# Attention block with adaptive layer norm: group 0's projections from scaled weights, and modulation rows in PSUM

## What was changed

In group 0 the weights are scaled before they are multiplied. The scales are loaded, spread over all partitions, one 256 KB tile for each of the six projections. VectorE makes (code - 8) x scale, ScalarE copies the high part, and GpSimd (first two) or VectorE (other four) subtracts to get the low part. Three matmuls instead of two are then done for each block of rows, all four blocks add up in one bank, and nothing is combined afterwards. VectorE reads the bank twice, times the sine table and times the cosine table; GpSimd only adds. Silu is computed on a 128x4 tile; TensorE spreads it into a bank, from which it is copied to SBUF for the first modulation, and read directly for the second and third. The scheduler's costs and all of its preferences are new, so the order changes in every group. Groups 1 to 7 compute as before.

```diff
+FIRST_ITEMS = [("project", j, KT * c + KT - 1) for j in range(PROJ) for c in range(2)] + ITEMS[2 * KT * PROJ:]
...
+def low_on_pool(j):
+
+    return j < 2
...
+    for i, (kind, j, u) in enumerate(FIRST_ITEMS):
+        room = [reader(*FIRST_ITEMS[i - RING])] if i >= RING else []
+        if kind == "scores":
+            names = work[0, "scores", j, u][2]
+            names[:] = room + [x for x in names if x[1] not in ("combine", "first_part", "max")]
+            continue
+        c = u // KT
+        for kt in range(KT):
+            names = [(0, "w_low", j, 0), (0, ("x_low_a", "x_low_b")[c], kt, 0)] + room * (kt == 0)
+            work[0, "project", j, KT * c + kt] = ("pe", 0.69, names, 0.0)
+            if kt:
+                del work[0, "combine", j, KT * c + kt]
+        whole = (0, "project", j, KT * c + KT - 1)
+        if j == PROJ - 1:
+            work[0, "first_part", j, KT * c] = ("act", 0.49, [whole, (0, "rot_low", j - 3, c)], 0.0)
+            work[0, "turn_v", c, 0] = (*work[0, "turn_v", c, 0][0:2], [(0, "first_part", j, KT * c)], 0.0)
+            continue
+        del work[0, "first_part", j, KT * c]
+        room = (0, "rot_low", j - 3, c) if j >= 3 else (0, "w_scaled", PROJ - 1, 1) if j == 2 else whole
+        work[0, "rotate", j, c] = ("dve", 0.68, [whole, (0, "swap", j - 1, c) if j else (0, "turn_x", ST - 1, 0)], ROPE_ARRIVAL)
+        work[0, "cosine", j, c] = ("dve", 0.68, [(0, "rotate", j, c), room], 0.0)
+        work[0, "rot_sum", j, c] = ("pool", 1.27, [(0, "swap", j, c), (0, "cosine", j, c)], 0.0)
...
+    also(0, ("out", 0, 1), ("columns", 2, KT - 1))
...
-NEAR, LATE, SETTLE = 0.45, 0.085, 41.4
-PREFERENCE, LEAD = 34.8, 4.5
...
+NEAR, LATE, SETTLE = 0.45, 0.085, 27.4
+PREFERENCE, LEAD = 22.6, 5.8
...
-        c_row, silu_row = prob_13[:, 0:H], prob_13[:, H:2 * H]
+        silu_row = prob_13[:, 0:H]
+        w_scaled = [prob_13[:, H * (i + 1):H * (i + 2)] for i in range(3)] + [prob_64[:, 4 * CH:5 * CH], part_b[:, :], prob_13[:, H:2 * H]]
+        w_scaled = [w.rearrange("p (k n) -> p k n", k=KT) for w in w_scaled]
+        w_first_lo = [half_[:, :, :, :].rearrange("p a h q -> p a (h q)")[:, :, 0:GC] for half_ in (ctx_hi, ctx_lo)]
...
+                if j == PROJ - 1:
+                    sp.wait_ge(w_first_hi, 1)
+                    sp.wait_ge(w_first_lo_a, 1)
+                sp.dma_start(w_scaled[j].rearrange("p k n -> p (k n)"), first_s[j:j + 1, :].to_broadcast([P, KT * P])).then_inc(code_loaded[j], 16)
...
-            def first_group_codes(j, part):
+            def first_low(j):
 
                 cols = slice(j * HD, (j + 1) * HD)
-                pool.wait_ge(code_loaded[j], 32)
-                pool.tensor_scalar(w_hi[:, 2 * part:2 * part + 2, cols], codes_in[part][:, :, cols], -ZERO, 1.0,
-                                   ALU.add, ALU.mult).then_inc(codes_first, 1)
+                pool.wait_ge(w_first_hi, j + 1)
+                for i in range(2):
+                    kts = slice(2 * i, 2 * i + 2)
+                    ins = pool.tensor_tensor(w_first_lo[i][:, :, cols], w_scaled[j][:, kts, :], f32(w_hi[:, kts, cols]), ALU.subtract)
+                ins.then_inc(w_first_lo_a, 1)
...
-                pool.tensor_tensor(a, a, cos_s[:, cols], ALU.mult).then_inc(rot_cos, 1)
-                pool.wait_ge(rot_cos, rope(n, i))
+                if n:
+                    pool.tensor_tensor(a, a, cos_s[:, cols], ALU.mult).then_inc(rot_cos, 1)
+                    pool.wait_ge(rot_cos, rope(n - 1, i))
+                else:
+                    pool.wait_ge(first_cos, i + 1)
                 pool.tensor_tensor(a, a, rot_b[i % 2], ALU.add).then_inc(rot_sum, 1)
...
+            def first_high(j):
+
+                act.wait_ge(codes_first, 2 * j + 2)
+                copy(w_hi[:, :, j * HD:(j + 1) * HD], w_scaled[j], w_first_hi)
...
+                if n == 0:
+                    copy(proj_ring[j % 3][:, cols], first_project_at(j, c), first_done)
+                    return
...
+                silu_link(dve.tensor_scalar(e, e, 1.0, None, ALU.add))
+                silu_link(dve.reciprocal(e, e))
+                silu_link(dve.tensor_tensor(small[:, 16:20], x, e, ALU.mult))
+
+            def scaled(j, part):
+
+                cols, kts = slice(j * HD, (j + 1) * HD), slice(2 * part, 2 * part + 2)
+                if part == 0:
+                    dve.wait_ge(code_loaded[j], 48)
+                dve.scalar_tensor_tensor(w_scaled[j][:, kts, :], codes_in[part][:, :, cols], -ZERO, w_scaled[j][:, kts, :],
+                                         ALU.add, ALU.mult).then_inc(codes_first, 1)
+
+            def first_low(j):
+
+                cols = slice(j * HD, (j + 1) * HD)
+                dve.wait_ge(w_first_hi, j + 1)
+                for i in range(2):
+                    kts = slice(2 * i, 2 * i + 2)
+                    ins = dve.tensor_tensor(w_first_lo[i][:, :, cols], w_scaled[j][:, kts, :], f32(w_hi[:, kts, cols]), ALU.subtract)
+                ins.then_inc(w_first_lo_b, 1)
+
+            def first_rotated(j, c, dst, table, done):
+
+                scale = 1.0 if j == 0 else SCALE
+                dve.scalar_tensor_tensor(dst, first_project_at(j, c), scale, table[:, c * CH:(c + 1) * CH], ALU.mult, ALU.mult).then_inc(done, 1)
+
+            def first_rotate(j, c):
+
+                i = 2 * j + c
+                if i == 0:
+                    dve.wait_ge(rope_loaded, 32)
+                    dve.wait_ge(ln_turned, ln(ST - 1, 0))
+                if i >= 2:
+                    dve.wait_ge(rot_swapped, rope(0, i) - 2)
+                dve.wait_ge(slot_filled, slot_item(0, "project", j, KT * c))
+                first_rotated(j, c, rot_p[i % 2], sin_s, rot_mul)
+
+            def cosine(j, c):
+
+                if j >= 3:
+                    dve.wait_ge(rot_lo, rope(0, 2 * (j - 3) + c))
+                elif j == 2:
+                    dve.wait_ge(codes_first, 2 * PROJ)
+                first_rotated(j, c, proj_ring[j % 3][:, c * CH:(c + 1) * CH], cos_s, first_cos)
 
             def columns(b, c):
 
+                dve.wait_ge(*((silu_ps, 2) if b else (silu_copied, 1)))
                 dve.wait_ge(mod_loaded[c], 16 * (b + 1))
+                silu = out_ps[1][:, :] if b else silu_row
                 for v in range(2):
-                    ins = dve.tensor_tensor_reduce(out=mod_w[c][:, v, :], in0=mod_w[c][:, v, :], in1=silu_row, scale=1.0,
+                    ins = dve.tensor_tensor_reduce(out=mod_w[c][:, v, :], in0=silu, in1=mod_w[c][:, v, :], scale=1.0,
                                                    scalar=float(b < 2 and v), op0=ALU.mult, op1=ALU.add,
                                                    accum_out=mod_col[:, 2 * b + v, c:c + 1])
                 ins.then_inc(mod_cols_done, 1)
...
+            def silu_rows(i):
+
+                if i == 0:
+                    pe.wait_ge(silu_chain, 3)
+                else:
+                    pe.wait_ge(h_lo_done, KT)
+                for kt in range(KT):
+                    mm = pe.matmul(out_ps[1][:, kt * P:(kt + 1) * P], small[:, 16 + kt:17 + kt].to_broadcast([P, P]), ident[:, :],
+                                   start=True, stop=True)
+                mm.then_inc(silu_ps, 1)
...
+            def first_projection(j, u):
+
+                c, kt = u // KT, u % KT
+                if kt == 0:
+                    first_free_bank(2 * j + c)
+                    pe.wait_ge(*((w_first_lo_a, j + 1) if low_on_pool(j) else (w_first_lo_b, j - 1)))
+                if j == 0:
+                    pe.wait_ge((x_lo_done, h_lo_done)[c], kt + 1)
+                mm = product(first_project_at(j, c), (w_hi[:, kt, j * HD:(j + 1) * HD], w_first_lo[kt // 2][:, kt % 2, j * HD:(j + 1) * HD]),
+                             (h_hi[:, kt, c * CH:(c + 1) * CH], h_lo[:, kt, c * CH:(c + 1) * CH]), kt == 0, kt == KT - 1)
+                if kt == KT - 1:
+                    mm.then_inc(slot_filled, 1)
...
```

More of the change, by code:

```diff
@@ L124, in group_tasks @@
         j, c = i // 2, i % 2
-        work.add("dve", 0.95, "rotate", j, c, [("combine", j, KT * c + KT - 1, 0), ("swap", j - 1, c, 0) if j else ("turn", ORDER[0], ORDER[0], 1)])
+        work.add("dve", 1.05, "rotate", j, c, [("combine", j, KT * c + KT - 1, 0), ("swap", j - 1, c, 0) if j else ("turn", ORDER[0], ORDER[0], 1)])
         work.add("act", 1.29, "swap", j, c, [("rotate", j, c, 0)] + [("rot_sum", j - 1, c, 0)] * (j >= 1))
@@ L169, in group_tasks @@
     return work
-EARLY = ("scales", "codes", "project", "first_part", "combine", "rotate", "swap", "rot_sum", "rot_high", "rot_low", "turn_v",
+EARLY = ("scales", "codes", "project", "first_part", "combine", "rotate", "cosine", "swap", "rot_sum", "rot_high", "rot_low", "turn_v",
          "v_high", "v_low")
@@ L246, in program_tasks @@
     first_layernorm_tasks(table)
-    table.add("act", 0.6, "silu_exp", 0, 0, (), 3.0)
-    table.add("dve", 2.0, "silu", 0, 0, [("silu_exp", 0, 0, 0)])
+    table.add("act", 0.3, "silu_exp", 0, 0, (), 2.5)
```

(108 more changed lines are left out.)

75 lines of the change are left out of this document (37 added, 38 removed), and 9 rows, old and new, of the table TILE_FAVOUR.

## What the kernel has to compute

```python
# x: 1024 x 512; 32 query heads, 8 key and value heads, head size 128
mod = (silu(c) @ wmod).reshape(1, 6, 1, -1)        # shift, scale, gate, twice
h = layernorm(x) * (1 + ca) + sa
def dequant_matmul(x, qw, scales):                  # scales: one row for each 128 input rows
    return x @ ((qw - 8.0) * repeat(scales, 128, axis=0))
q, k, v = (dequant_matmul(h, qw, s) for q, k, v)    # 512 -> 4096, 1024, 1024
q, k = apply_rope(q, cos, sin), apply_rope(k, cos, sin)   # x * cos + rotate_half(x) * sin
attn = softmax(causal(q @ k.T / sqrt(128)))
x = x + ga * dequant_matmul(attn @ v, qw_o, scales_o)
h = layernorm(x) * (1 + cb) + sb
x = x + gb * ffn(h)        # dense 512 x 512, bias, and two of eight low-rank experts
```

## Baseline

| | us |
|---|---|
| median of 3 runs | 1028.13 (1028.08 to 1028.33) |
| the profiled execution, its own time | 1027.31 |
| its span in the profile | 1025.5 |
| PE busy | 949.2 (93%) |
| DVE (VectorE) busy | 922.8 (90%) |
| POOL (GpSimd) busy | 790.0 (77%) |
| ACT (ScalarE) busy | 737.6 (72%) |
| mean granted clock | 0.968 |

### One profiled run, no edit

How to read it: one execution, slowest core, us unless ns; L and a number is a source line. 1 busy time by engine, 2 the same in 40 slices (tenths; PEclk the granted TensorE clock), 3 DMA queues, 4 the chain that set the end, 5 groups by cost and what they waited for, 6 DMA issues and landing times.

```text
span 1025.5 us, 17445 instructions
## 1 busy us (share of the span) xinstructions
PE 949.2 (93%) x5316; PEld 788.9 (77%) x5316; DVE 922.8 (90%) x2146; ACT 737.6 (72%) x1535; POOL 790.0 (77%) x757
## 2 busy tenths in 40 slices
PE   3667999999999999999999999999999999999798
PEld 2335887789778987788778977898778868897576
DVE  8998889989999899988998899989998899898654
ACT  2454778787887788777878788778877777777541
POOL 5696559966899679967997689967996799667850
PEclk8567999999999999999999999999999999999899
DMA  9400200012000210011000200021001101201002
GB/s 321 139 21 11 73 12 1 1 25 70 11 1 12 65 31 1 1 52 53 1 2 22 70 14 2 11 59 36 1 1 52 32 1 41 71 24 53 23 0 82
DMA packets 20156, 38.41 MB, mean 37 GB/s; under 512 B 3160, under 2 KB 6624, under 8 KB 20064
## 3 DMA queue, kind: packets, MB, share of 16 engines
q1 hardware_dynamic: 20064, 37.30, 11.6%
HBM read 35.20 MB, written 2.10 MB: 36 GB/s over the span
## 4 chain that ended last, share of the span: by engine, by line
PE 47%; DVE 25%; POOL 12%; issue 12%; ACT 4%; DMA 0%; DVEq 0%; ACTq 0%; POOLq 0%
PE bank L1550 8%; DVE proj_f L1262 7%; PE bank L1453 5%; PE bank L1455 5%; PE bank L1454 5%; PE ring L1514 4%; DVE prob L1275 4%; PE ring L1534 4%; PE ring L1536 4%; PE ring L1535 4%; POOL acc L937 4%; PE bank L1571 3%; PE bank L1572 3%; DVE prob L1325 3%; POOL proj_f L903 3%
## 5 line engine op out<-in xcount | busy, mean ns | idle before, releaser
L944 POOL TENSOR_SCALAR prob<-prob,inv_sum 128x1024 f32<-128x1024 f32 (+7 forms) x256 | 193.8, 765 | 131.8 <-DVE inv_sum L1286 130.5
L1086 ACT ACTIVATE prob<-prob,neg_max 128x1024 f32<-128x1024 f32 (+7 forms) x256 | 197.6, 773 | 63.6 <-DVE neg_max L1325 62.5
L1514 PE MATMUL ring<-h_hi,w_hi 128*128 128x512 f32 x384 | 172.7, 450 | 47.2 <-DVE w_f L1262 25.3
L1332 DVE TENSOR_TENSOR pt_lo<-bank,pt_hi 128x512 fp32r<-128x512 f32 x288 | 196.4, 682 | 11.7 <-ACT pt_hi L993 10.8
L993 ACT ACTIVATE pt_hi<-bank 128x512 fp32r<-128x512 f32 x288 | 170.7, 595 | 43.9 <-PE bank L1550 27.6
L1550 PE MATMUL bank<-ident,prob 128*128 128x128 f32 x1152 | 173.9, 275 | 1.6 <-DVE pt_lo L1332 0.6
L1550 PEld LDWEIGHTS bank<-ident,prob 128*128 128x128 f32 x1152 | 141.3, 142 | 35.0 <-DVE pt_lo L1332 4.7
L1514 PE MATMUL ring<-h_lo,w_hi 128*128 128x512 f32 x384 | 159.5, 415 | 0.0
L1325 DVE CUSTOM_DVE_ANT_0 prob<-ring,mask 128x512 f32<-128x512 f32 (+5 forms) x256 | 135.1, 532 | 11.7 <-PE ring L1536 10.3
L1514 PEld LDWEIGHTS ring<-h_hi,w_hi 128*128 128x128 f32 x384 | 76.5, 199 | 89.1 <-DVE w_f L1262 36.7
L1262 DVE SCALAR_TENSOR_TENSOR proj_f<-ring,scales,proj_f 128x512 f32<-128x512 f32 x192 | 142.1, 740 | 2.6 <-PE ring L1514 0.9
(11 more groups left out here) (159 smaller groups left out, 2139.1 us busy)
## 6 DMA issues: line engine op xcount, KB each, us to landing
w_int<-in_qkv_w SPq DMA_DIRECT2D x28, 384.0 KB, 3.1
w_int<-in_o_w SPq DMA_DIRECT2D x32, 256.0 KB, 2.6
acc<-in_mod_t SPq DMA_DIRECT2D x12, 512.0 KB, 4.6
prob<-in_hid SPq DMA_DIRECT2D x4, 512.0 KB, 6.0
out_x<-acc SPq DMA_DIRECT2D x8, 256.0 KB, 2.0
cos_s<-in_hid SPq DMA_DIRECT2D x4, 256.0 KB, 2.7
sin_s<-in_hid SPq DMA_DIRECT2D x4, 256.0 KB, 3.6
w_int<-in_qkv_w SPq DMA_DIRECT2D x6, 128.0 KB, 7.5
```

The source lines that it names most:

```text
L944: ins = pool.tensor_scalar(probs(t, g), probs(t, g), inv_sum[:, u:u + 1], 1.0, ALU.mult, ALU.mult)
L1086: ins = act.activation(probs(t, h + i), probs(t, h + i), ACT.Exp, bias=neg_max[:, u:u + 1], scale=-1.0, accum_out=row_sum[:, u:u + 1])
L1332: dve.tensor_tensor(pt_lo[:, u, :], pt_ps[u][:, :], f32(pt_hi[:, u, :]), ALU.subtract).then_inc(pt_lo_done, 1)
L1514: mm = pe.matmul(project_at(j, u), w_hi[:, kt, j * HD:(j + 1) * HD], h[:, kt, c * CH:(c + 1) * CH], start=h is h_hi, stop=h is h_lo)
```

## On the chip

New time over old: 0.9848, so faster.

The changed kernel takes 1011.34 us (median of 4, 1010.18 to 1015.51) against 1028.11 us (1027.58 to 1028.33) for the kernel before on the same chip: a ratio of 0.9848, with a 95% interval of 0.9833 to 0.9864. That is 17 us less by the medians and 14 to 17 us by the interval. The profiled execution spans 1008.4 us, before 1025.5.

The account below looks back on a forecast made before the run. VectorE was taken to bound group 0's projections: 26.7 us of combining and 6 us of modulation removed, 17.5 us added, net 15 us off the kernel's 1028.11 us, giving 1013 us, range 1002 to 1024 us.

Parts of the forecast that it names:

- VectorE sets the pace of group 0's projections: Group 0's projections, 70 to 80 us: VectorE is busy 9.62 of 10 us, TensorE 6.33 at clock 0.67.
- add a little: Group 0: GpSimd with one rotary product less per block, and a shorter silu, give a small unsized gain.
- 15 us net relief on VectorE: Group 0: VectorE loses 26.7 us of combining and 6 us of modulation, gains 17.5 us of new work.
- The combining steps: Group 0, VectorE: 36 steps removed, 24 x 745 ns and 12 x 745 ns, 26.7 us.
- the cosine products: Group 0, VectorE: ten products added, about 0.75 us each.
- The twenty weight steps: Group 0, VectorE: twenty half-size steps added to scale and split the weights, an estimated 0.5 us each.
- the modulation's products save 0.4 us each when one input is in PSUM: Modulation on VectorE: 16 of 24 products of 1135 ns lose one SBUF input, perhaps 0.4 us each, 6 us.
- TensorE, fed without long waits, gets full clock, and the stretch takes about 50 us: Group 0's projections: 2.4 GHz granted for most; about 50 us instead of 64, bounded by VectorE's remaining work.
- The fear that 144 matmuls would be too much: Group 0's projections: VectorE still delays TensorE, clock near 0.67, 144 matmuls need 70 us; 1034 us, slower at 0.10.
- what is won in group 0 reaches the end nearly whole: Whole kernel: TensorE is the limit from 100 us on, so ending group 0's stretch earlier saves 15 us overall.
- a few us either way: All later groups: their newly computed order can move the time a few us up or down.

## Afterwards

### Why the prediction was right about the total and wrong about two of its parts

The time forecast was 1013 us, with 15 us off the kernel; measured were 1011.34 us and 17 us. Behind that stand two misses that nearly cancel: group 0 won 28 us, not 15, and 11 us of it did not arrive. That the total came out so near is luck. The point by which group 0's gain is read here is the first split: the start of the first low part of transposed probabilities, which closes the first tile's softmax.

**The main cause.** The kernel is faster because VectorE and GpSimd together have far less to do before group 0's attention can start. By the first split VectorE had been busy 96.2 us before and 68.1 us after, GpSimd 74.7 and 52.7 us, and that point moved from 106.2 to 78.3 us. Both count. In the changed kernel, 30 repeated products (20.7 us) put back on VectorE cost 11.3 us, and a cosine product for each of ten blocks (13.6 us) put back on GpSimd cost 9.3 us. In the kernel before, cutting the combining products by 18.8 us gave 8.3 us, cutting GpSimd's cosine products by 10.8 us gave 5.2 us, and both gave 15.9 us. So a microsecond of either was worth between 0.4 and 0.7 us. At one half (an estimate from these runs) VectorE's 28.1 us and GpSimd's 22.0 us less are worth some 25 us, near the 27.9 measured.

The two reliefs are not independent. With only GpSimd's cosine products cut, VectorE's busy time up to the first split fell too, from 96.2 to 90.4 us, so part of what GpSimd's relief is worth goes through VectorE; how much was not tried. Nor is all of group 0's gain parted into its pieces. With both cuts the kernel before still reaches the first split at 91.2 us, 12.9 us after the changed kernel. Silu(c) read from PSUM is one piece: with it read from SBUF the changed kernel gets there at 85.1 us. What the shorter silu, the sine products from PSUM and the new order inside group 0 give was argued from busy times alone.

**Step: VectorE sets the pace of group 0's projections.** Half right. It was busy nearly all of that stretch, 62.2 of 65 us, and TensorE's waits there, 26.0 us, all ended with its results. But its results pass through ScalarE to GpSimd and back, and GpSimd, the last of the five busy times, was as full as VectorE, the third, in the kernel before between 60 and 80 us:

```profile
60.00:70.00 10.00, 6.72 (x17) 3.84 (x16) 9.63 (x12) 5.19 (x9) 9.84 (x7) 0.67 0.01 2
```

The prediction said that GpSimd's relief would "add a little". This is the step that failed: putting ten cosine products back on it cost 9.3 of the 17 us.

**Step: 15 us net relief on VectorE.** Mis-sized; it was 28.1 us by the first split. The combining steps were rightly put at 26.7 us and the cosine products nearly so (6.8 us against 7.5). The twenty weight steps cost more, 16.3 us against 10: with no GpSimd operation beside them they took 0.41 to 0.43 us, under the 0.5 us estimated, but up to 1.56 us beside one. Against that stood what the prediction had left out or made small. Silu is computed on 4 columns instead of 512 (a reciprocal of 178 ns for one of 3352, some 4 us in all). The sine product reads PSUM (680 ns for 1161, 5 us). The modulation's products gave 10.6 us instead of 6, 1.4 us of it because two of them move behind the first split; the gate's steps, 3.4 us, move behind it as well.

**Step: the modulation's products save 0.4 us each when one input is in PSUM.** Right in kind, too small in size. With that row read from SBUF again, ten of them took 1666 ns each instead of about 680, and the kernel took 5.7 us more. It is not the memory alone that makes such a product slow but GpSimd's work beside it. Of the 24 products in the kernel before, all with two inputs in SBUF, the five that ran with no GpSimd operation of more than one column beside them took 662 to 691 ns, and the slowest of the others 1804. The relief works both ways: beside such products GpSimd took 1.75 us for a split of q that takes 1.30 us beside products that read PSUM. The Trainium skill, page "SBUF — State Buffer", section "SBUF: two separate sides", says that VectorE with two inputs in SBUF and a GpSimd operation that reads SBUF compete for one pair of ports, and that the one that starts first keeps it for its whole instruction. The traces of both kernels agree with it.

**Step: TensorE, fed without long waits, gets full clock, and the stretch takes about 50 us.** Right in kind, and better than reckoned: the 144 matmuls took 43.7 us, against 69.6 us for 96 before. In the kernel before, with TensorE busy 42.2 of the 65 us from 27 us on, the granted clock averaged 0.63. In the changed kernel it was busy 33.8 of the 36 us from 29 us on, and the clock averaged 0.95; ahead of that, matmuls start 0.43 us apart, as at half clock. The Trainium skill, page "TensorE: Matmul & The Clock Gate", part 1, calls the throttled clock the default, which activity releases; this agrees with the two stretches. Two readings behind the step were off. The projections began at 22.2 us and not at 27.4, so the old stretch was 70 us and not 64. At half clock the matmuls start 0.43 us apart and not 0.52, so 144 of them are 62 us and not 75. The fear that 144 matmuls would be too much did not come true: with 48 of them left out the kernel took no less (1011.34 us, between 1008.47 and 1014.04).

**Step: what is won in group 0 reaches the end nearly whole.** Wrong for the change as it was made, though right of the pipeline. The first split of the last group came 26.1 us earlier than before, so the groups between gave back 1.8 of 27.9 us. The last group gave back most of the rest, because the change also recomputed its order: with the last group's tasks alone put back into their old order, the changed kernel took 999.48 us, about 28 us less than the kernel before. The prediction had allowed "a few us either way" for the new order; it was 12. In the new order TensorE is busy only 4.14 of the ten microseconds from 940, waits 7.5 us in one piece for the router's top-two chain on VectorE, and then has half clock for the next ten. That wait is a sign and not the cause by itself: with the chain moved behind more work the wait was gone, and the kernel took 1011.62 us. Which of the other moves in the last group's order matter was not tried.

### What to carry to other kernels

Where a block passes from engine to engine and back, an engine that is busy 96% of the time need not be the only limit. Look for a second one that is nearly full in some window of that stretch (here GpSimd, 9.84 and 9.60 of ten microseconds), and count relief of each at a part of its size. When a change comes with a newly computed order, treat the order as a second change: compare the same milestones at the start, the middle and the end of both kernels. Here a loss in a stretch whose work the change doesn't touch came from order alone, and was worth 12 us. More matmuls can be free while TensorE waits for others: 48 of 144 cost nothing that could be measured here.

### What the runs showed of the hardware that was not expected

A VectorE product with both inputs in SBUF stretched from 0.67 to 1.77 us within the changed kernel (median 0.69, eight of them), while the same product with one input in PSUM took 0.672 to 0.687 us in all sixteen cases. An operation on 8 columns took 222 ns on VectorE, with one input in PSUM, and 386 to 424 ns on GpSimd, so cutting 512 columns to 8 leaves a quarter to a third of the time. A reciprocal of 128x512 on VectorE took 3352 ns, five times a product of that size.
